# A graph network kernel: query columns read from SBUF at a register offset, a reordered prologue, and three extra raw gathers

## The diff under test

Query columns stay in SBUF, in a layout with the heads outermost, and TensorE reads a group's 32 columns of each head at an offset held in a register, which it loads from the row of bases. The table `query_cols` and the sync queue's window loads of the first stage are gone. The lowest and highest targets reach one partition by four transposes on TensorE in place of a trip through device memory. In the prologue, the second normalization of the rows stands ahead of the copies of the weight products; two clears move from GpSimd to ScalarE, in six parts each; the loads of the targets and of the first edges change order, and all later weights are loaded behind the prologue's copies. GpSimd gathers 127, 124 and 64 rows of the raw input into the last slot of the ring, waits for them, and then starts the first stage, which overwrites them.

```diff
-        query_cols = nc.dram_tensor("query_cols", (ZF, NP, HEADS), F32).ap()
-        lohi_dram = nc.dram_tensor("lohi_dram", (2, G), F32).ap()
...
-        queryT = sb("queryT", [P, NP, HEADS])
+        queryT = sb("queryT", [P, HEADS, NP])
...
-        Qw = sb("Qw", [ZF, RING, W, HEADS])
...
         def first_edges_sync(sp, r, first):
             if not first:
                 load_first_edges(sp)
-            load_rest(sp, True, first)
+            with nc.sync.Fori(1, STEPS) as it:
+                for off in range(RING):
+                    load_edges(sp, it, off, True)
+            for off in range(G - STEPS * RING):
+                load_edges(sp, STEPS, off, True)
...
-            def scores(it, off, js):
+            def scores(it, off, js, base):
 
                 if 0 in js:
-                    pe.wait_ge(s_win[slot(off)], 16 * (uses(it, off) + 1))
                     pe.wait_ge(s_ztc, at(it, off) + 1)
                 for j in js:
                     last = nc.tensor.matmul(p_s[:, :, 0, j, :], zT[0:ZF, off % 2, j * P:(j + 1) * P],
-                                            Qw[:, slot(off), :, :].rearrange("p n h -> p h n"),
-                                            start=True, stop=True)
+                                            queryT[0:ZF, :, bass.ds(base, W)], start=True, stop=True)
...
             transpose_rows(0, 0, range(J))
-            scores(0, 0, range(J))
+            pe.wait_ge(s_base, 2)
+            b = bases_of(nc.tensor, 0, RING + 1)
+            scores(0, 0, range(J), b[0])
             transpose_rows(0, 1, range(J))
             for off in range(RING):
-                turn(0, off)
+                turn(0, off, b[off + 1])
             with nc.tensor.Fori(1, STEPS) as it:
+                b = bases_of(nc.tensor, at(it, 1), RING)
                 for off in range(RING):
-                    turn(it, off)
-            turn(STEPS, 0, next_two=(True, False))
-            turn(STEPS, 1, next_two=(False, False))
+                    turn(it, off, b[off])
+            b = bases_of(nc.tensor, at(STEPS, 1), 1)
+            turn(STEPS, 0, b[0], rows=False)
+            turn(STEPS, 1, rows=False)
             window_sums(STEPS, 1)
...
-                sp.dma_start(dst_rows, dst.rearrange("(p a e) -> p a e", a=2, e=GE)).then_inc(s_dst, 16)
-                for off in range(2):
-                    load_edges(sp, 0, off, False)
+                load_edges(sp, 0, 0, False)
+                dst_v = dst.rearrange("(p a e) -> p a e", a=2, e=GE)
+                for c in (slice(0, 96), slice(96, G // 2)):
+                    sp.dma_start(dst_rows[c, :, :], dst_v[c, :, :]).then_inc(s_dst, 16)
+                load_edges(sp, 0, 1, False)
                 tab = source_rows.rearrange("(t p) d -> p t d", p=P)
                 sp.wait_ge(s_h, 1)
...
-                sp.wait_ge(s_lohi, 1)
-                for k in range(2):
-                    sp.dma_start(lohi_dram[k, :].rearrange("(p a) -> p a", a=2), lohi[:, k, :]).then_inc(s_lod, 16)
-                sp.wait_ge(s_lod, 32)
-                sp.dma_start(base0[:, :, :], lohi_dram.rearrange("(o k) g -> o k g", o=1)).then_inc(s_lor, 16)
                 sp.wait_ge(s_wp, 2)
                 sp.dma_start(uWA[D + 1:D + 2, :], cntW[:, :]).then_inc(s_tab, 16)
-                for n, (a, b) in enumerate(CHUNKS):
-                    sp.wait_ge(s_qqc, n + 1)
-                    sp.dma_start(query_cols[:, a:b, :], queryT[0:ZF, a:b, :]).then_inc(s_tab, 16)
                 first_edges_sync(sp, 0, True)
...
-                nc.gpsimd.memset(best[:, :, :], NO_MAX).then_inc(s_pool, 1)
+                nc.gpsimd.memset(ones[:, :], 1.0).then_inc(s_pool, 1)
                 pool.wait_ge(s_pool, 4)
-                nc.gpsimd.memset(acc[:, :, :], 0.0).then_inc(s_pool, 1)
-                pool.wait_ge(s_pool, 5)
-                nc.gpsimd.memset(ones[:, :], 1.0).then_inc(s_pool, 1)
-                pool.wait_ge(s_pool, 6)
+                pool.wait_ge(s_idx[0], 16)
+                for j, n in enumerate((127, 124, 64)):
+                    nc.gpsimd.indirect_dma_start(
+                        z[0:n, RING - 1, j, 0:D], None, x[:, :],
+                        bass.IndirectOffsetOnAxis(ap=idx[0:n, 0, j:j + 1].bitcast(U32), axis=0)).then_inc(s_early, 16)
+                pool.wait_ge(s_early, 48)
                 first_edges_gpsimd(pool, 0, True)
...
-                for to, of in late_loads[:4]:
-                    act.dma_start(to, of).then_inc(s_late, 16)
                 deviation(act, 1, A)
                 deviation(act, 2, B)
+                act.wait_ge(s_pool, 1)
                 for n, (a, b) in enumerate(CHUNKS):
                     act.wait_ge(s_tp, n + 1)
                     nc.scalar.copy(nodesT[0:D, a:b], pT[:, n % 2, 0:b - a]).then_inc(s_tc, 1)
-                for to, of in late_loads[4:]:
+                    for of, value in ((best, NO_MAX), (acc, 0.0)):
+                        nc.scalar.activation(of[:, :, a:b],
+                                             wide(node_id[:, a:b].unsqueeze(1), [P, HEADS, b - a]),
+                                             ACT.Copy, scale=0.0, bias=value).then_inc(s_fill, 1)
+                for to, of in late_loads:
                     act.dma_start(to, of).then_inc(s_late, 16)
...
                 center(dve, X, H, T, B)
+                rescale(dve, H, 1, A).then_inc(s_h, 1)
+                rescale(dve, H, 2, B).then_inc(s_h, 1)
...
-                rescale(dve, H, 1, A).then_inc(s_h, 1)
                 dve.wait_ge(s_wt, 2)
...
-                rescale(dve, H, 2, B).then_inc(s_h, 1)
...
-                        dve.wait_ge(s_lor, 16)
+                        dve.wait_ge(s_lor, 1)
+                        link(dve, nc.vector.tensor_copy(
+                            base0[:, :, :].rearrange("o k (p a) -> o k a p", a=2),
+                            pW[0:1, 1, 0:2 * G].rearrange("o (k a p) -> o k a p", k=2, a=2)))
...
-                    nc.vector.tensor_copy(queryT[0:ZF, a:b, :].rearrange("p n h -> p h n"),
-                                          pS[0:ZF, n % 2, :, 0:b - a]).then_inc(s_qqc, 1)
+                    nc.vector.tensor_copy(queryT[0:ZF, :, a:b], pS[0:ZF, n % 2, :, 0:b - a]).then_inc(s_qqc, 1)
...
+                    if n == NC - 2:
+                        pe.wait_ge(s_wp, 2)
+                        pe.wait_ge(s_lohi, 1)
+                        for k in range(2):
+                            for t in range(2):
+                                c = (2 * k + t) * (G // 2)
+                                last = nc.tensor.transpose(pW[0:1, 1, c:c + G // 2], lohi[:, k, t:t + 1],
+                                                           ident[0:G // 2, 0:G // 2])
+                        last.then_inc(s_lor, 1)
```

More of the change, by code:

```diff
@@ L163, in build @@
         R_out = acc[:, 0, :].rearrange("p (t n) -> p t n", t=NT)
-        queryT_flat = queryT[:, :, :].rearrange("p n h -> p (n h)")
+        queryT_flat = queryT[:, :, :].rearrange("p h n -> p (h n)")
         msgT = queryT_flat[:, 0:NP]
@@ L202, in build @@
         s_lohi = sem("lohi_ready")
-        s_lod = sem("lohi_out")
-        s_lor = sem("lohi_row_in")
+        s_lor = sem("lohi_row_ready")
+        s_fill = sem("sums_and_maxima_cleared")
+        s_early = sem("raw_rows_gathered")
         s_source = sem("source_rows_out")
@@ L348, in load_edges, with load_window @@
                          ea_g[bass.ds(g, 1), :, :, :].rearrange("g p j d -> p (g j) d")).then_inc(s_ea[s], 16)
-        def load_window(sp, off, base, query):
+        def load_window(sp, off, base):
             s = slot(off)
[L353 to L356, removed]
+            sp.dma_start(Wg[D + ED:P, s, :], target_rows[bass.ds(base, W), :]).then_inc(s_win[s], 16)
         def gathered(r, it, off):
@@ L385, in load_first_edges, with load_rest @@
                 load_edges(sp, 0, off, False)
-        def load_rest(sp, query, first):
+        def load_rest(sp, first):
             sp.wait_ge(s_base, 2)
             b = bases_of(nc.sync, 0, RING)
-            if first and query:
-                sp.wait_ge(s_tab, 16 * (1 + NC))
-            elif first:
+            if first:
                 sp.wait_ge(s_tab2, 16 * NC)
             for off in range(RING):
-                load_window(sp, off, b[off], query)
+                load_window(sp, off, b[off])
             with nc.sync.Fori(1, STEPS) as it:
@@ L468, in window_sums, with turn @@
                 last.then_inc(s_agg, 1)
-            def turn(it, off, next_two=(True, True)):
+            def turn(it, off, base=None, rows=True):
                 turn_scores(it, off)
-                if next_two[0]:
-                    scores(it, off + 1, [0])
-                if next_two[1]:
+                if base is not None:
+                    scores(it, off + 1, [0], base)
+                if rows:
                     transpose_rows(it, off + 2, [0])
-                if next_two[0]:
-                    scores(it, off + 1, [1])
```

(38 more changed lines are left out.)

## The computation

```python
def layer0(x, src, tgt, edge_attr):                # attention, 2 heads of 64
    h = layernorm(x, ln1_g, ln1_b)
    q, k, v = h @ Wq + bq, h @ Wk + bk, h @ Wv + bv
    e = edge_attr @ We
    alpha = sum(q[tgt] * (k[src] + e), -1) / sqrt(64)
    a = segment_softmax(alpha, tgt)
    out = segment_sum(a * (v[src] + e), tgt) @ Wp + bp + x
    return gelu(layernorm(out, ln2_g, ln2_b) @ W1 + b1) @ W2 + b2 + out

def layer1(nodes, row, col, edge_attr):            # message passing
    m = relu(concat(nodes[row], nodes[col], edge_attr) @ mW1 + mb1) @ mW2 + mb2
    agg = segment_sum(m, col)
    return relu(concat(nodes, agg) @ uW1 + ub1) @ uW2 + ub2

x = layernorm(x + layer0(x, src, dst, edge_attr))
x = layernorm(x + layer1(x, src, dst, edge_attr))
```

## The kernel as it stood

| what | before |
|---|---|
| time, median of 3 runs | 2279.58 us (2277.7 to 2281.48) |
| profiled execution, span from first to last instruction | 2277.5 us |
| TensorE (PE) busy | 1747.3 us, 77% of the span |
| TensorE weight loads (PEld) busy | 1566.3 us, 69% |
| VectorE (DVE) busy | 866.3 us, 38% |
| ScalarE (ACT) busy | 369.1 us, 16% |
| GpSimd (POOL) busy | 1554.1 us, 68% |
| POOL, 1616 gathers: busy, idle just before them | 1527.2 us, 653.4 us |

### Profiler output for the unedited kernel

One profiled execution on the slowest core, in us unless ns is written; L12 is line 12 of the kernel. 1 busy time (PEld: TensorE's weight loads), 2 busy tenths in 40 slices (PEclk: granted clock), 3 DMA queues, 4 the chain that ended last, 5 costly groups with the idle time before them and its releaser, 6 DMA issues. The chain is left out here.

```text
span 2277.5 us, 39436 instructions
## 1 busy us (share of the span) xinstructions
PE 1747.3 (77%) x10516; PEld 1566.3 (69%) x10516; DVE 866.3 (38%) x2998; ACT 369.1 (16%) x683; POOL 1554.1 (68%) x1631
## 2 busy tenths in 40 slices
PE   5029888788888888888887878788778877788786
PEld 2029777787777777777766767677667766667674
DVE  6016555555555555555563222222222222222223
ACT  0002222222222222222222111111111111111111
POOL 6307777777777777777614777777777777777770
PEclk9999999999999999999999677766776777776776
DMA  4103222222222222222113222222222222222220
GB/s 66 38 23 51 46 46 45 45 46 45 46 45 45 46 44 46 45 45 46 33 23 68 45 43 45 43 43 43 45 44 43 44 44 43 43 44 43 44 35 19
DMA packets 431212, 98.81 MB, mean 43 GB/s; under 512 B 393438, under 2 KB 404629, under 8 KB 431168
## 3 DMA queue, kind: packets, MB, share of 16 engines
q1 hardware_dynamic: 378376, 45.06, 13.0%
q0 software_dynamic: 51712, 53.06, 12.9%
q10 hardware_dynamic: 1080, 0.20, 0.0%
HBM read 91.55 MB, written 6.56 MB: 43 GB/s over the span
## 5 line engine op out<-in xcount | busy, mean ns | idle before, releaser
L369 POOL DMA_INDIRECT z<-source_rows,idx x1616 | 1527.2, 945 | 653.4 <-issue 491.3
L443 PEld LDWEIGHTS banks<-Qw,zT 97*128 97x128 f32 x1616 | 446.3, 339 | 97.1 <-DMA Qw<-query_cols 96.8
L443 PE MATMUL banks<-Qw,zT 97*128 97x64 f32 x1616 | 426.3, 365 | 96.4 <-DMA Qw<-query_cols 96.4
L950 DVE COPY zT<-banks 128x512 f32<-128x512 f32 x202 | 139.7, 692 | 798.1 <-PE banks L863 711.0
L432 PE MATMUL banks<-ident,z 128*128 128x128 f32 x808 | 304.2, 429 | 170.7 <-DMA z<-source_rows,idx 166.0
L863 PE MATMUL banks<-ident,z 128*128 128x128 f32 x808 | 263.6, 377 | 202.0 <-DMA z<-source_rows,idx 182.8
L863 PEld LDWEIGHTS banks<-ident,z 128*128 128x128 f32 x808 | 173.5, 238 | 235.3 <-issue 195.2
L432 PEld LDWEIGHTS banks<-ident,z 128*128 128x128 f32 x808 | 194.4, 270 | 204.5 <-DMA z<-source_rows,idx 176.3
L872 PE MATMUL banks<-Wg,zT 128*128 128x128 f32 x1616 | 329.4, 368 | 3.1 <-DMA Wg<-target_rows 3.1
L890 PE MATMUL banks<-z,hid 128*128 128x32 f32 x1616 | 325.6, 314 | 0.5 <-ACT hid L928 0.3
L890 PEld LDWEIGHTS banks<-z,hid 128*128 128x128 f32 x1616 | 312.1, 268 | 19.4 <-ACT hid L928 0.9
(11 more groups left out here) (135 smaller groups left out, 1234.5 us busy)
## 6 DMA issues: line engine op xcount, KB each, us to landing
z<-in_edge_attr_dram SPq DMA_DIRECT2D x404, 64.0 KB, 2.3
z<-source_rows,idx POOLq DMA_INDIRECT x1616, 2.5
idx<-in_src_dram SPq DMA_DIRECT2D x404, 2.0 KB, 1.6
tgt<-in_dst_dram SPq DMA_DIRECT2D x404, 2.0 KB
Qw<-query_cols SPq DMA_DIRECT2D x202, 24.2 KB
Wg<-target_rows SPq DMA_DIRECT2D x202, 16.0 KB
query_cols<-queryT SPq DMA_DIRECT2D x6, 388.0 KB
target_rows<-acc SPq DMA_DIRECT2D x6, 256.0 KB, 2.3
```

Of the source, the lines that this page charges most:

```text
L369: nc.gpsimd.indirect_dma_start(z[:, s, j, 0:D], None, source_rows[:, :], bass.IndirectOffsetOnAxis(ap=idx[:, s, j:j + 1].bitcast(U32), axi ...
L443: last = nc.tensor.matmul(p_s[:, :, 0, j, :], zT[0:ZF, off % 2, j * P:(j + 1) * P], Qw[:, slot(off), :, :].rearrange("p n h -> p h n"), st ...
L950: nc.vector.tensor_copy(zT[:, off % 2, :], p_zt[:, off % 2, :]).then_inc(s_ztc, 1)
```

## A guess before measuring

The prediction took GpSimd's gathers, one every 1.25 us, to set the pace, with a 90.26 us stop for the query table. Its sum was 2279.6 - 90 - 5 + 1.5 = 2186 us; it predicted 2185 us, between 2174 and 2200.

## Timing with the edit

Run time went down by 4.4%.

The changed kernel took 2179.77 us (median of 4 runs, 2177.64 to 2180.12) beside 2278.8 us for the kernel before (4 runs in the same comparison, 2277.7 to 2281.48). The ratio is 0.9564, with a 95% interval of 0.955 to 0.9577.

What follows compares the result with a forecast made beforehand.

Steps and rivals of the forecast that it cites:

- the change removes GpSimd's whole stop of 90 us: Head of the first edge stage: GpSimd's queue runs without a gap after ten groups, saving the whole 90 us.
- a slot free before GpSimd asks for it: First edge stage: TensorE frees a slot about every 4 us, so GpSimd finds one for the eleventh group near 83 us.
- the first scores, foretold near 58 us: First edge stage: TensorE can score group 0 once the last query chunk and bases are in SBUF, near 58 us.
- a table "written to memory and read back in small pieces": Head of the first edge stage: TensorE's 96.45 us wait was put down to the query table's round trip in small pieces.
- 5 us from the prologue, limited by the sync queue: Prologue: clears moved to ScalarE let normalized rows and first gather come sooner; sync queue's loads limit this to 5 us.
- 1 to 2 us for TensorE's loads of the bases behind the last gather: Behind the last gather: loading the bases on TensorE costs 1 to 2 us, entered in the sum as 1.5.
- The raw gathers "add nothing": Before the first edge stage: the three raw gathers end before the normalized rows are ready, so no time changes.
- The other side, TensorE slowed beyond the gathers' 5.0 us a group: First edge stage: register offsets and base loads stretch TensorE's group from 3.9 to 5.6 us, about 2322 us; slower given 0.03.

## Looking back

### Why the prediction was right, and where its terms were off

**The main cause.** Before the change a table of query columns was written to device memory by transfers of 97 rows, and those ran on one DMA engine of sixteen: with all compute engines idle the trace shows a DMA share of 0.06 and 26 GB/s. TensorE's first scores waited for it 96.45 us, no slot of the ring came free, and GpSimd, whose gathers set the pace at 1.25 us each, stopped for 90.26 us. With the columns kept in SBUF and nothing else changed the kernel took 2189.97 us in place of 2277.51 us. With the round trip kept and each of its writes issued as 96 rows and one row, the DMA engines moved 290 GB/s at a share of 0.94, GpSimd stopped for 5.0 us, and the kernel took 2189.34 us. So what cost most of the 88 us was not the trip to device memory but the row count of its writes. Keeping the columns in SBUF is one of two ways to nearly the same gain: in the traces the first stage's last gather left 88.5 us sooner with it, and 85.5 us sooner with the writes split. The Trainium skill, page "DMA: Bandwidth & Descriptors", section "Why a DMA increments its semaphore by 16 and not by 1", says that such a transfer runs on the largest number of engines up to 16 that divides the size of the outermost dimension (of those above size 1) on both of its sides. By that, 97 rows get one engine and 96 get all, and the traces agree: 26 against 290 GB/s.

**The step "the change removes GpSimd's whole stop of 90 us": right.** After the change the eleventh group's first gather follows the tenth group's last after 0.30 us. The condition for it, a slot free before GpSimd asks for it, held too: the sync queue began to load the first freed slot at 68.73 us, and GpSimd reached the eleventh group at 73.90 us. That the first scores, foretold near 58 us, came at 57.37 is in part luck: the 58 us stood for the old prologue and held nothing for loading the bases. With the columns in SBUF alone, and so the old prologue, the first scores came at 62.28 us, behind 3.79 us in which TensorE waited for nothing that the profile shows, where it loads the bases; in the full change a prologue about 5 us shorter made up for it.

**The reason given for the wait, a table "written to memory and read back in small pieces": wrong.** One write was 388 KB in 97 rows, that is 4 KB a row; those pieces were not small. They stood one behind another on one engine. What was read back was small, 24.2 KB a window, but the first scores stood only 3.1 us behind the first of these reads (153.44 to 156.50). The sum did not hang on it, since it took the measured stop, but whoever had believed it would have looked for a better layout where splitting one transfer sufficed.

**The term "5 us from the prologue, limited by the sync queue": about half of what it was.** The first gather came 9.9 us sooner (33.24 to 23.34), and the kernel with the columns in SBUF alone took 10 us more than the full change. Two paths end in the write of the normalized rows: VectorE's work on the rows, and the sync queue's loads ahead of the write. The prediction saw that moving the clears shortens the first, and took the second as much the same as before. They are the same loads, but the targets went from one transfer of 101 rows to 96 and 5, and that shortened the second. With the clears back on GpSimd alone the kernel took 2190.88 us: VectorE's copies took 5.10 us again. With the targets in one transfer alone it took 2191.18 us: the rows were ready as early as after the full change, but the issue of two loads ahead of their write took 7.74 and 1.19 us, and that of the two writes 5.00 and 5.49 us. With either of the two undone the gain of the new prologue is gone; together they give about 10 us. A third part, the second normalization of the rows ahead of VectorE's copies of the weight products, was not undone by itself, so what it adds to the two stays open.

**The term "1 to 2 us for TensorE's loads of the bases behind the last gather": not seen.** From the last gather's end to the end of the stage's last sums it is 13.9 us before and 14.0 us after. Inside the stage TensorE waited 50.0 us in 19 places for nothing that the profile shows, 2.6 us at the head of every ten groups, where it loads their bases; the gathers' pace hides it. This term and the one before account for the forecast's miss: 2186 less 5 less 1.5 is 2179.5 us, and 2179.77 was measured.

**The raw gathers "add nothing": not contradicted.** Without them the ratio to the kernel before is 0.9575 (0.9559 to 0.9591), against 0.9564 with them. In the traces the stage's last gather leaves 2.0 us later without them, but only 0.6 us of that is there at the eleventh group; whether they cause the 0.6 us is open.

**The other side, TensorE slowed beyond the gathers' 5.0 us a group, did not come.** A turn of TensorE (its work on one group) that waited for nothing took about 4.0 us (1020.19 to 1024.23 in its timeline) with the register offsets, and at the stage's end it waited for gathered rows.

### What to carry to other kernels

A steady DMA share of 0.06 while one transfer is waited for can be one engine of sixteen: look at the row count of the transfer, and if it is a prime such as 97 or 101, split off a part that sixteen divides, before building a way around the transfer. When a ring stops, follow its chain to the slowest transfer; what looks like a wait of the gathers was a write three steps away. And where two paths meet, undo each alone: here either one took back the whole 10 us. When two variants come out at the same time, compare them stage by stage: here one had 4.1 us from a higher granted clock in a last part that the edit does not touch.

### What had not been expected of the hardware

- A transfer with an awkward row count can hold the queue that issues what comes behind it: behind 101 rows in one transfer, the issue of a 2 KB load took 7.74 us and of a write of rows 5.00 us, in place of 0.43 and 0.38 us behind 96 rows and 5. The first load behind it took only 0.44 us; why the second is held and not the first is not shown.
- Copies of 97 and of 65 columns on VectorE took 0.21 and 0.18 us alone, and 4.04 and 5.10 us beside a long clear on GpSimd in the kernel before, each ending within 0.1 us of the clear. The Trainium skill, page "SBUF — State Buffer", section "Who interferes with whom", says that an instruction of VectorE in a two-port mode, which a copy can enter, and one of GpSimd shut each other out for a whole instruction; the trace of the kernel with the clears back on GpSimd agrees, where the copy ended at 19.92 and the clear at 19.88 us. The traces do not name the mode.
- ScalarE did the same two clears in seven parts each, not six: 12 parts of about 1.05 us and two of about 0.4 us, between its other work. VectorE's copies of query columns beside them took 1.23 us, and 1.21 to 1.23 us with no clear beside them. The copies that the clears on GpSimd had held ran before these parts began.
